# Second attention on fp32r tiles in two 64-row groups, fed image by image; first attention's next scores ahead of its third turn

## The chip, the cores and the metric

One Trainium2 chip, one NeuronCore. The time is the device time of one launch in microseconds; the median of the runs is compared. Engines are called PE (TensorE), ACT (ScalarE), DVE (VectorE), POOL (GpSimd) and SP (SyncE, which here only issues DMAs). Sums over the contraction rows are made on PE, and results land in PSUM, in 8 banks of 512 fp32 columns on 128 partitions.

## The reference, cut to what matters

Input x is (2, 32, 32, 128): two images of 1024 tokens, 128 channels. Four layers follow each other:

```
x = L0(x)   # q,k,v = x@qkv_w+b; 8 heads of 16; 7x7 neighbourhood attention with a relative bias table;
            # out@proj_w+proj_b, times a sigmoid gate, plus x; layer norm
x = L1(x)   # depthwise 3x3 convolution (centre tap zeroed) plus x
x = L2(x)   # q = x@Wq+bq; k, v from the reflect-padded image (3 pixels each side)
            # energy = q.k for every pair; softmax over the 38*38 keys; out = softmax @ v; gamma*out + x
x = L3(x)   # AFNO: 2-D FFT, block MLP, soft shrink, inverse FFT; Galerkin attention; MLP 128-1024-128 with gelu
```

A padded key equals an inner key, so L2 is computed over 1024 keys, with the values and the softmax sum weighted by how often each token occurs (1, 2 or 4 times: the constant `mult`).

## The kernel before, in words

Activations lie as 128 channels by 2048 tokens, in four tiles of 512 (tiles 0 and 1 are image 0). Every engine has one stream of instructions in program order, written out by hand; semaphores (`sem(name)`) are counted up by the producer and waited for by the consumer.

**First attention (L0).** 32 units of work: an 8x16 block of queries, four heads. In step s of the loop at L684 PE turns (transposes) the softmax weights of unit s-1 in 2 or 3 blocks of keys (`l0_turn`), multiplies unit s-2 with its values (`l0_values`), makes the scores of unit s+1 (`l0_scores`, 4 matmuls on 16 rows each) and does one side job in bank 7 (`l0_job`: the projections and values of image 1, then gate, denominators and the norm of image 0). 16 units (0 to 7 and 16 to 23) have a third turn, in bank 4 again; it stands behind the values and ahead of the scores. ACT takes the step in the order: exponential of head 0, turned block 0, head 1, turned block 2, head 2, the side job's result of the step before, head 3 (L1124). The next side job of PE waits for that result.

**Between the attentions.** Denominators and output projection of image 1, its gate and norm, the convolution of image 0 (5 taps on PE as matmuls with diagonal matrices, `kd`, 4 on DVE) and then of image 1, the projections to q and k (`project`), the values, and for q and k a split into three bf16 parts (`split` on ACT, DVE and POOL). The parts are stored to DRAM (`store_parts`) and loaded into `stk` (`load_stack`): 96 rows hold six products of a part of q with a part of k, so that one bf16 matmul makes fp32 scores. A stack holds one image and one group of four heads, 4 stacks in 3 buffers.

**Second attention (L2).** Eight blocks n (image, head group, half of the queries). First pass: 16 units a block (128 queries, one head, 1024 keys, 2 matmuls into two banks); DVE reduces each to the row maximum (L1426). DVE then splits the maxima in two bf16 parts, PE turns them, DVE copies them to `mt`, and 4 DMAs write them as rows 96 and 97 of the q stack (`maxima`, L474). Second pass: 32 units a block (`l2_second`: 128 keys by 512 queries of a head, 98 rows, so that score minus maximum comes out), ACT's exponential (L1165), and per four of them the values, `l2_values`: 4 fp32 matmuls on 32 columns each, into bank 7. First-pass units of block n+1 stand between second-pass units of block n, spread by a counter:

```
upto = min(U2 + LEAD2 + (s + 1) * U2 // NCH, NB2 * U2)
while h != 1 and issued < upto and (issued % U2 < U2 - 1 or 4 * s + h >= last_unit + MAX_DELAY):
```

The first pass uses banks 0 to 3 in pairs, the second 4 to 6, the values 7. The last block has no first pass beside it. After L2 the kernel goes on with L3, which the change does not touch.

## Time and profile before

| | |
|---|---|
| median of 2 runs | 630.21 us (629.80 to 630.62) |
| the profiled execution's own time | 630.15 us |
| its span | 628.0 us |
| busy: PE, DVE, ACT, POOL | 537.1, 387.8, 356.7, 38.6 us |
| granted TensorE clock, mean over the span | 0.926 |

The span is what the trace covers; the profiled execution took 2.15 us more than it. Busy time of an engine is the union of its instructions. PE records matmuls (an fp32 matmul is two records), and PEld the weight loads, which overlap them. [...]

### The profile page before, as it was taken

To read this page: it belongs to the slowest core of one execution; us is meant where nothing else is said; L and a number is where in the kernel's file an instruction comes from. 1 tells how busy PE (TensorE), PEld (TensorE's weight loads), DVE (VectorE), ACT (ScalarE), POOL (GpSimd) and SP (SyncE) were. 2 spreads that over 40 slices of the span, in tenths; PEclk is the share of its full clock that TensorE was granted. 3 is DMA by queue.
4 is the path that set the end of the run, shared out by engine and by line. 5 is a ranking of instruction groups with operands and counts; after the bars stand their busy time and mean duration, and the time that the engine had idled before them with its cause. 6 is when DMAs were issued, how large, how long until landed. Compare 5 with 4: busy or idle time off the path is not lost.

```text
span 628.0 us, 9303 instructions
## 1 busy us (share of the span) xinstructions
PE 537.1 (86%) x3532; PEld 265.3 (42%) x3532; DVE 387.8 (62%) x719; ACT 356.7 (57%) x705; POOL 38.6 (6%) x47
## 2 busy tenths in 40 slices
PE   5889988898979552999999999998988987667997
PEld 2655664554425000223223222222474474543886
DVE  2456554365546571887888888810645646866986
ACT  2677777677254101377777777788855535405553
POOL 5000000021014002000000000002100000000000
PEclk9999999999989655699999999999997999879999
DMA  8600000000018996000430000000000000000000
GB/s 306 250 2 2 1 3 2 1 2 1 0 53 136 117 176 199 1 1 2 64 39 2 2 1 2 2 1 2 0 2 1 1 1 2 1 0 1 0 34 34
DMA packets 8276, 22.65 MB, mean 36 GB/s; under 512 B 1698, under 2 KB 5026, under 8 KB 7074
## 3 DMA queue, kind: packets, MB, share of 16 engines
q1 hardware_dynamic: 8232, 22.06, 15.2%
q8 instruction: 28, 0.46, 0.3%
q14 instruction: 16, 0.13, 0.1%
HBM read 17.80 MB, written 4.19 MB: 35 GB/s over the span
## 4 chain that ended last, share of the span: by engine, by line
PE 68%; ACT 12%; DVE 7%; DMA 6%; SPq 3%; issue 2%; POOL 0%; ACTq 0%
PE ps L392 62%; PE ps L570 5%; DMA scr<-r_o 3%; SPq L445 3%; ACT r_p L1062 2%; DMA r_stk<-mt 2%; ACT r_p L1054 2%; DVE mx L1426 2%; ACT r_p L1026 1%; ACT r_p L1028 1%; ACT r_p L1165 1%; DVE r_p L1500 1%; DVE r_prt L1494 1%; DMA xt<-in_xT 1%; DVE r_prt L1504 1%
## 5 line engine op out<-in xcount | busy, mean ns | idle before, releaser
L392 PE MATMUL ps<-r_stk 98*128 98x512 bf16 (+3 forms) x768 | 162.7, 410 | 29.2 <-DMA r_stk<-mt 16.0
L1165 ACT ACTIVATE r_p<-ps 128x512 f32<-128x512 f32 x256 | 132.6, 624 | 90.9 <-PE ps L392 90.1
L1426 DVE TENSOR_REDUCE mx<-ps 128x1 f32<-128x1024 f32 x128 | 151.0, 1220 | 50.3 <-PE ps L392 50.2
L392 PEld LDWEIGHTS ps<-r_stk 98*128 98x128 bf16 (+2 forms) x768 | 53.1, 127 | 160.6 <-issue 42.2
L392 PE MATMUL ps<-r_p,r_v 128*32 128x512 f32 (+3 forms) x832 | 81.1, 483 | 0.9 <-ACT r_p L1165 0.9
L1351 DVE CUSTOM_DVE_ANT_0 r_p<-ps,r_tab 128x209 f32<-128x209 f32 (+1 forms) x128 | 45.0, 401 | 32.1 <-PE ps L392 32.1
L1054 ACT ACTIVATE r_p<-r_p,mx 128x209 f32<-128x209 f32 (+1 forms) x128 | 58.0, 485 | 2.9 <-DVE mx L1351 2.9
L1062 ACT ACTIVATE r_p<-ps 95x512 f32<-95x512 f32 (+2 forms) x48 | 28.5, 594 | 33.6 <-PE ps L570 33.6
L570 PE MATMUL ps<-cst,r_p 128*95 128x128 f32 (+2 forms) x320 | 44.8, 280 | 2.0 <-ACT r_p L1054 1.1
L570 PEld LDWEIGHTS ps<-cst,r_p 128*95 128x95 f32 (+2 forms) x320 | 36.3, 151 | 18.7 <-ACT r_p L1054 9.2
L1359 DVE COPY r_p<-ps 95x512 f32<-95x512 f32 (+1 forms) x32 | 22.0, 686 | 24.5 <-PE ps L570 24.5
L1250 ACT ACTIVATE r_stk<-ps,vec 128x512 f32<-128x512 f32 x32 | 22.1, 691 | 21.8 <-PE ps L392 21.8
L392 PEld LDWEIGHTS ps<-r_p,r_v 128*32 128x32 f32 (+3 forms) x832 | 17.9, 109 | 23.3 <-issue 11.6
L1284 DVE TENSOR_TENSOR r_stk<-r_o,r_stk 128x512 f32<-128x512 f32 x12 | 10.2, 899 | 28.1 <-ACT r_stk L1017 28.1
L392 PE MATMUL ps<-xt,w 128*128 128x512 f32 (+1 forms) x40 | 19.2, 666 | 9.0 <-DMA xt<-in_xT 5.9
L392 PE MATMUL ps<-r_o,cst 128*128 128x512 f32 x40 | 20.8, 650 | 3.5 <-ACT r_stk L1105 2.8
L1548 DVE TENSOR_TENSOR hidlo<-r_stk,hidhi 128x512 fp32r<-128x512 f32 x32 | 22.2, 693 | 1.1
L392 PE MATMUL ps<-r_stk,r_tab 64*128 64x384 f32 (+1 forms) x96 | 20.7, 550 | 1.9 <-DVE r_stk L1450 1.9
L392 PE MATMUL ps<-cst,r_stk 128*32 128x64 f32 (+5 forms) x392 | 19.1, 256 | 1.2 <-issue 1.2
L1291 DVE SCALAR_TENSOR_TENSOR r_p<-ps,vec,r_p 128x512 f32<-128x512 f32 x14 | 10.5, 751 | 13.8 <-ACT r_p L1028 13.7
L392 PE MATMUL ps<-w,x 128*114 128x128 f32 (+1 forms) x112 | 15.2, 282 | 4.0 <-ACT r_v L1048 1.8
L392 PEld LDWEIGHTS ps<-cst,r_stk 128*32 128x32 f32 (+3 forms) x392 | 17.1, 128 | 3.0 <-issue 2.0
(185 smaller groups left out, 667.1 us busy)
## 6 DMA issues: line engine op xcount, KB each, us to landing
r_stk<-scr SPq DMA_DIRECT2D x48, 128.0 KB, 8.3
r_tab<-in_tab SPq DMA_DIRECT2D x4, 836.0 KB, 13.8
r_tab<-in_w SPq DMA_DIRECT2D x1, 2688.0 KB, 16.6
scr<-r_prt SPq DMA_DIRECT2D x4, 384.0 KB, 3.1
scr<-r_o SPq DMA_DIRECT2D x4, 384.0 KB, 17.4
cst<-in_cst SPq DMA_DIRECT2D x1, 1124.5 KB, 18.4
r_tab<-in_tab SPq DMA_DIRECT2D x2, 532.0 KB, 7.4
...
```

The lines of the kernel that those rows point to most:

```text
L392: return nc.tensor.matmul(out, lhsT, rhs, start=start, stop=stop, **kw)
L445: sp.dma_start(stk[HD * r:HD * (r + 1), s, a].rearrange("p h n -> p (h n)"), src).then_inc(sem(f"stk{layer}_{b}"), 16)
L570: last = nc.tensor.transpose(ps[0:n, 4 + kb % 2, C * h:C * (h + 1)], score[:, u % 2, h, o:o + n], ident)
L1054: nc.scalar.activation(score[:, u % 2, h, 0:n], score[:, u % 2, h, 0:n], ACT.Exp, bias=mx[:, HG * (u % 2) + h:HG * (u % 2) + h + 1], scale ...
L1062: nc.scalar.activation(pt[0:n, 3 * (u % 2) + kb, :], ps[0:n, 4, :], ACT.Copy).then_inc(sem("ptA"), 1)
L1165: nc.scalar.activation(pa2[:, u % 12, :], ps[:, l2_bank(u), :], ACT.Exp).then_inc(sem("exp2"), 1)
L1250: nc.scalar.activation(hidraw[:, cnt % GRING, :], ps[:, cnt % 6, :], ACT.Gelu, bias=vv(f"bup{cnt % FF}")).then_inc(sem("gelu"), 1)
L1291: v.scalar_tensor_tensor(t1s(k, t), centred, vv(g), rss(k, t), ALU.mult, ALU.mult).then_inc(sem("ng"), 1)
L1351: v.tensor_tensor_reduce(score[:, u % 2, h, 0:n], ps[:, h, 0:n], table(rb, half, HG * g + h), -1.0, 3.0e38, ALU.add, ALU.min, mx[:, i:i + ...
L1359: v.tensor_copy(pt[0:n, 3 * (u % 2) + 1, :], ps[0:n, 5, :]).then_inc(sem("ptD"), 1)
L1426: v.tensor_reduce(mx[:, 4 * h + qt:4 * h + qt + 1], ps[:, bank:bank + 2, :], AXIS.XY, ALU.max)\
L1548: v.tensor_tensor(hidlo[:, s, :], hidraw[:, g, :], hidhi[:, s, :].bitcast(F32), ALU.subtract).then_inc(sem("hidlo"), 1)
```

## The change

1. **Tiles of the second attention.** q and k of two heads stand in one tile, `stkr`, in fp32r: head e of a pair in rows 64e to 64e+47, as three copies of 16 rows of which one holds the low part and the others the high part. They are made by the projection itself with weights that repeat each head's columns three times (`triple`), so there are 16 projections of 128 rows by 1024 tokens (`project2`, 32 fp32 matmuls of 512 columns) where there were 8 of 512 tokens. The low part comes off by ACT (`xb` or `lw`), POOL (`lowr`) and DVE or POOL. No part goes through DRAM any more.
2. **First pass.** A unit is now a pair of heads, 128 queries, half of the keys: 2 matmuls, one in each 64-row group, into the two banks; DVE reduces it to two maxima. There are 16 a block as before.
3. **Maxima.** DVE joins the halves (`mm16`), writes the negative maxima in two parts into a zeroed tile `zmaxr`, PE turns it with 8 transposes, and DVE adds the result onto the q tile (rows 48 and 49 of each group), 1024 columns.
4. **Second pass.** A unit reads 50 rows of one 64-row group; neighbouring units lie in different groups in turn.
5. **Image by image.** Only image 0 is convolved and (for its first head group) projected ahead of the attention. What image 1 still needs (output projection `heads`, `centre`, `variance`, `conv`, `values`) and the other projections (`proj` 4 to 15) are entries of one list, `l2_order`, between the first-pass units. Each takes the place of a unit in the ring of two bank pairs. The list up to entry `before[u]` is issued ahead of second-pass unit u, in even steps over 28 of a block's 32 units.
6. **First attention.** In a step with a third turn the next scores stand ahead of it. POOL normalises heads 4 to 7 in place of DVE; ACT's copy of the identity to bf16 is gone.

```diff
+L2_JOBS = {(0, 2): ("heads", 0), (0, 5): ("proj", 4), (0, 8): ("centre", 0), (0, 11): ("proj", 5), (0, 14): ("variance", 0),
+           (1, 0): ("proj", 6), (1, 3): ("proj", 7), (1, 8): ("conv", 0),
+           (2, 2): ("values", 1), (2, 4): ("proj", 8), (2, 8): ("proj", 9), (2, 12): ("proj", 10), (3, 2): ("proj", 11),
+           (4, 2): ("proj", 12), (4, 6): ("proj", 13), (4, 10): ("proj", 14), (4, 14): ("proj", 15)}
...
+    for n in range(2 * NB):
+        for r in range(16):
+            order.append(("first", n, r))
+            if n and r == 1:
+                order.append(("max", n - 1, 0))
...
+        a = at["max", n, 0] + 1
+        b = at["max", n + 1, 0] + 1 if n + 1 < 2 * NB else a
+        before += [a + min((k + 1) * (b - a) // 28, b - a) for k in range(32)]
...
                 if s > 1:
                     l0_values(s - 2)
+                if s + 1 < NU:
+                    l0_scores(s + 1)
                 if s <= NU and len(BLOCKS[unit(s - 1)[1]]) == 3:
                     l0_turn(s - 1, 2)
-                if s + 1 < NU:
-                    l0_scores(s + 1)
                 l0_job(s)
...
+            def l2_first(n, r, bank):
...
+                for e in range(2):
+                    rows = slice(64 * e, 64 * e + PARTS)
+                    last = mm(ps[:, bank + e, :], stkr[rows, b % 3, 0, pr, q0:q0 + 128], stkr[rows, b % 3, 1, pr, tile(kh)])
+                last.then_inc(sem("s1_2"), 1)
...
-                mm(ps[:, l2_bank(u), :], stk[0:K2_L2, b % 3, 1, h, 128 * c:128 * c + 128],
-                   stk[0:K2_L2, b % 3, 0, h, tile(qh)]).then_inc(sem("s2_2"), 1)
+                pr, rows = h // 2, slice(64 * (h % 2), 64 * (h % 2) + PARTS + 2)
+                mm(ps[:, l2_bank(u), :], stkr[rows, b % 3, 1, pr, 128 * c:128 * c + 128],
+                   stkr[rows, b % 3, 0, pr, tile(qh)]).then_inc(sem("s2_2"), 1)
...
+            for u in range(32 * NB2):
+                while issued < before[u]:
+                    l2_entry(issued)
+                    issued += 1
+                l2_second(u)
+                if u % 4 == 3 and u > 4:
+                    l2_values(u // 4 - 1)
...
+            def maxima(n):
...
+                v.tensor_tensor(mm16[:, :], m[:, 0:16], m[:, 16:32], ALU.max).then_inc(sem("m16"), 1)
...
+                v.tensor_scalar(zr[:, :, PARTS], mm16[:, :], -1.0, None, ALU.mult).then_inc(sem("zhi"), 1)
...
+                v.scalar_tensor_tensor(zr[:, :, PARTS + 1], mm16[:, :], -1.0, z[:, :, PARTS], ALU.mult, ALU.subtract).then_inc(sem("zmax"), 1)
...
+                    v.tensor_reduce(mx[:, o:o + 2], ps[:, bank:bank + 2, :], AXIS.X, ALU.max).then_inc(sem("p1"), 1)
...
+                    v.tensor_tensor(stkr[:, b % 3, 0, :, tile(qh)], ps[:, bank:bank + 2, :], stkr[:, b % 3, 0, :, tile(qh)].bitcast(F32), ALU.add).then_inc(sem("p1"), 1)
...
+                    g.tensor_scalar(lowr[:, :], xb[:, i % 2, :], vv(("ls_q", "ls_k")[a]), None, ALU.mult).then_inc(sem("low2p"), 1)
...
+                    g.tensor_tensor(stkr[:, b % 3, a, pr, :], xb[:, i % 2, :], lowr[:, :].bitcast(F32), ALU.subtract).then_inc(sem("sp2p"), 1)
```

PE's order in one step of the first attention that has a third turn; first before, then with the change (`ps<-r_p,r_v` with 32x128 are the values, `cst,r_p` with 76x128 the third turn, `r_stk` the next scores, `w,x` the side job, `cst,r_p` with 95x128 the next step's turns):

```order
L392 MATMUL ps<-r_p,r_v 32x128 x12
L570 MATMUL ps<-cst,r_p 76x128 x4
L392 MATMUL ps<-r_stk 128x266 x4
L392 MATMUL ps<-w,x 114x128 x4
L570 MATMUL ps<-cst,r_p 95x128 x8
```

```order
L425 MATMUL ps<-r_p,r_v 32x128 x12
L425 MATMUL ps<-r_stk 128x266 x4
L562 MATMUL ps<-cst,r_p 76x128 x4
L425 MATMUL ps<-w,x 114x128 x4
L562 MATMUL ps<-cst,r_p 95x128 x8
```

The four scores have moved ahead of the four transposes of the third turn; nothing else in the step has moved.

PE's order from the end of the first attention to the start of the second pass, before (`r_o,cst` are the denominators, `pad,r_v` the convolution, `x,w` and `w,x` projections and values, `r_stk` with 128x512 the scores, `identb` the turned maxima):

```order
L392 MATMUL ps<-r_o,cst 128x512 x4
L392 MATMUL ps<-pad,r_v 128x512 x10
L392 MATMUL ps<-r_stk,w 128x512 x4
L392 MATMUL ps<-x,w 128x512 x2
L392 MATMUL ps<-x,cst 128x512 x2
L392 MATMUL ps<-r_p,cst 128x512 x2
L392 MATMUL ps<-x,w 128x512 x2
L392 MATMUL ps<-pad,r_v 128x512 x10
L392 MATMUL ps<-x,w 128x512 x4
L392 MATMUL ps<-w,x 128x128 x16
L392 MATMUL ps<-r_stk 128x512 x32
L756 MATMUL ps<-identb,mcat 32x128
```

and with the change (`stkr` are the scores of both passes, `zmaxr` the turned maxima):

```order
L425 MATMUL ps<-r_o,cst 128x512 x4
L425 MATMUL ps<-pad,r_v 128x512 x10
L425 MATMUL ps<-x,w 128x512 x8
L425 MATMUL ps<-w,x 128x128 x8
L425 MATMUL ps<-stkr 128x512 x6
L425 MATMUL ps<-r_o,w 128x512 x4
L425 MATMUL ps<-stkr 128x512 x6
L425 MATMUL ps<-x,w 128x512 x2
L425 MATMUL ps<-stkr 128x512 x6
L425 MATMUL ps<-x,cst 128x512 x2
```

Ten matmuls of the convolution, the norm of image 1 and half of the values have left the stretch ahead of the first scores, and three more such jobs follow the rows shown before the maxima are turned.

PE's order around the maxima in a block without jobs, before and with the change (`r_p,r_v` with 32x512 are the values):

```order
L392 MATMUL ps<-r_stk 128x512 x3
L756 MATMUL ps<-identb,mcat 32x128
L392 MATMUL ps<-r_stk 128x512 x3
L392 MATMUL ps<-r_p,r_v 32x512 x4
L392 MATMUL ps<-r_stk 128x512 x8
```

```order
L425 MATMUL ps<-stkr 128x512 x7
L757 MATMUL ps<-cst,zmaxr 128x128 x8
L425 MATMUL ps<-stkr 128x512
L425 MATMUL ps<-r_p,r_v 32x512 x4
L425 MATMUL ps<-stkr 128x512 x4
L425 MATMUL ps<-r_p,r_v 32x512 x4
L425 MATMUL ps<-stkr 128x512 x8
```

Behind the turn there now stand six second-pass units (1, 4 and the first of the 8) and two sets of values (4 matmuls each) before the next first-pass pair; before, first-pass matmuls stood right behind the turn.

## Rows read from the trace of the kernel before

**Rows 1.** Busy time by stage; after the colon the stretch's length, then each engine's.
```profile
core 0: us, PE busy (x) PEld busy (x) DVE busy (x) ACT busy (x) POOL busy (x), PEclk, DMA share, GB/s
0.00:156.30 156.30, 130.05 (x1372) 82.57 (x1372) 77.85 (x307) 105.85 (x230) 18.24 (x30) 0.99 0.15 57
156.30:210.80 54.50, 43.76 (x115) 20.37 (x116) 28.22 (x40) 21.91 (x46) 9.92 (x10) 0.91 0.42 69
210.80:247.50 36.70, 16.56 (x34) 2.08 (x33) 20.62 (x20) 0.00 (x0) 0.00 (x0) 0.50 0.93 189
247.50:411.00 163.50, 161.42 (x858) 46.23 (x859) 134.45 (x130) 114.04 (x218) 3.81 (x4) 0.96 0.08 11
411.00:436.30 25.30, 23.13 (x141) 5.17 (x138) 0.39 (x3) 23.07 (x46) 0.56 (x1) 1.00 0.01 1
```

**Rows 2.** The critical chain, one step of the first attention (start, us, what).
```profile
93.84 0.80 PE ps L392 x24
94.64 0.58 PE ps L570 x4
...
95.24 0.59 ACT r_p L1062
95.83 0.41 ACT r_p L1054
96.24 0.58 ACT x L1090
...
96.86 1.13 PE ps L392 x2
```

**Rows 3.** The critical chain between the attentions' scores, its two longest pieces.
```profile
207.22 18.15 DMA scr<-r_o
...
233.49 13.94 DMA r_stk<-mt
```

**Rows 4.** Timeline of TensorE (start, us, instructions), 156 to 180 us.
```profile
161.43 8.75 PE L392 MATMUL ps<-pad,r_v 128*128 128x512 f32 x20
170.01 3.60 PE L392 MATMUL ps<-r_stk,w 128*128 128x512 f32 x8
```

**Rows 5.** Groups by line and form: busy us, mean ns, idle before.
```profile
L392 PE MATMUL ps<-w,x 128*128 128x128 f32 x32 | 4.2, 281 | 0.0
...
L1426 DVE TENSOR_REDUCE mx<-ps 128x1 f32<-128x1024 f32 x128 | 151.0, 1220 | 50.3 <-PE ps L392 50.2
...
L1275 DVE SCALAR_TENSOR_TENSOR mcat<-mx,mcat 128x16 bf16<-128x16 f32 x8 | 1.4, 175 | 0.3
...
L1598 POOL TENSOR_TENSOR r_stk<-r_o,r_stk 128x512 f32<-128x512 f32 x4 | 5.1, 1273 | 90.1 <-ACT r_stk L1101 90.1
...
L1620 POOL TENSOR_SCALAR r_tab<-r_tab,cst 128x512 f32<-128x512 f32 x2 | 3.1, 1566 | 43.6 <-DMA r_tab<-in_w 43.6
```

**Rows 6.** Timeline of the second pass, one step of four exponentials, 303 to 306 us.
```profile
303.07 1.91 PE L392 MATMUL ps<-r_stk 96*128 96x512 bf16 x8
303.71 2.36 DVE L1426 TENSOR_REDUCE mx<-ps 128x1 f32<-128x1024 f32 x2 [0.19 <-PE ps L392]
303.93 2.07 ACT L1165 ACTIVATE r_p<-ps 128x512 f32<-128x512 f32 x4 [1.15 <-PE ps L392]
...
304.91 1.06 PE L392 MATMUL ps<-r_p,r_v 128*32 128x512 f32 x8
```

**Rows 7.** Timeline of TensorE, matmuls on 64 rows each, spectral MLP.
```profile
479.53 3.18 PE L392 MATMUL ps<-r_stk,r_tab 64*128 64x384 f32 x16
```

**Rows 8.** The critical chain, fp32r matmuls of the last MLP.
```profile
579.16 45.42 PE ps L392 x192
```

**Rows 9.** Timeline: the same two VectorE operations with GpSimd idle, and beside GpSimd.
```profile
156.29 1.04 DVE L1312 TENSOR_SCALAR x<-pad,vec 128x512 f32<-128x512 f32 x2
...
188.04 2.45 POOL L1563 TENSOR_TENSOR r_prt<-r_prt 128x512 bf16<-128x512 f32 x2 [9.04 <-ACT r_prt L1007]
...
188.14 2.63 DVE L1312 TENSOR_SCALAR x<-pad,vec 128x512 f32<-128x512 f32 x2
```

More of the change, by code:

```diff
@@ L38 @@
 NEG = -float(2 ** 100)
[L39 to L43 removed]
+PARTS = 3 * HD
+NPAIR = NH // 2
 QR, QC = 8, 16
@@ L701, in _, with tap @@
             pe.wait_ge(sem("kd"), 9)
[L702 to L714 removed]
+            def tap(t, k, bank):
+                i = PE_TAPS[k]
+                r0 = 16 * (t % 2) + i // 3
+                return mm(ps[:, bank, :], kd[:, i, :], pad[:, t // 2, r0:r0 + 16, i % 3:i % 3 + W], start=k == 0, stop=k == conv_end)
@@ L730, in _ @@
[L730 to L756 removed]
+            pe.wait_ge(sem("lnout"), 2)
@@ L1159, in take2 @@
                 nc.scalar.activation(oraw[:, n // 2, tile(n % 2)], ps[:, 7, :], ACT.Copy).then_inc(sem("accev2"), 1)
+            for e in range(at["max", 0, 0] + 1):
+                l2_entry(e)
             for u in range(32 * NB2):
+                for e in range(before[u - 1] if u else at["max", 0, 0] + 1, before[u]):
+                    l2_entry(e)
                 act.wait_ge(sem("s2_2"), u + 1)
@@ L1609, in _ @@
             residual0(1)
+            for i in range(4, 8):
+                normalised0(i)
+            pool.wait_ge(sem("tt0"), HG * NU)
+            g.memset(zmax, 0.0).then_inc(sem("zero_max"), 1)
             pool.wait_ge(sem("in_cst"), 16)
@@ L1674, in spread, with triple @@
         return out.reshape(w.shape[0], -1)
+    def triple(w):
+        out = np.zeros((w.shape[0], NPAIR, 2, 64), f)
+        for r in range(3):
+            out[..., HD * r:HD * (r + 1)] = w.reshape(w.shape[0], NPAIR, 2, HD)
+        return out.reshape(w.shape[0], -1)
     gate2 = np.zeros((4, C // 4, 4, C // 4), f)
@@ L1695, in pack @@
         v[f"bk0_{g}"] = spread(qkv_b[None, C:2 * C])[:, C * g:C * (g + 1)].T
+    for j, (w_, part) in enumerate((("bq", 2), ("bk", 1))):
+        both = triple(a[f"L2_conv_{w_}"][None])
+        one = np.zeros((C, 1), f)
+        one[[48, 49, 112, 113]] = j
+        low_ = np.zeros((C, 1), f)
+        for e in range(2):
+            low_[64 * e + HD * part:64 * e + HD * (part + 1)] = 1.0
+        v["ls_" + w_[1]] = low_
+        for p in range(NPAIR):
+            col = both[:, C * p:C * (p + 1)].T
+            v[f"{w_}2_{p}"] = np.where(one > 0, one, col)
+            if p < 2:
+                v[f"l{w_}_{p}"] = np.where(low_ > 0, col, 0.0).astype(f)
     for i in range(1, 4):
```

565 lines of the change are left out of this document (299 added, 266 removed).

## Prediction, made before the changed kernel ran

> **What bounds the kernel now.** I read the windows by stage first, then the critical chain, then the timeline inside one step of each stage. The first attention takes 156.3 us, 54.5 us pass until the first row maximum of the second attention is reduced, its first pass takes 36.7 us to the first second-pass score, and the second pass 163.5 + 25.3 us [rows 1]. The remaining 191.7 us (to the span's end at 628.0) the change leaves alone. The second pass is PE's: busy 161.4 of 163.5 us, at the full clock but for its start. [...]
>
> **First attention.** A step's chain is: values 0.80, third turn 0.58, ACT copies it 0.59, exponential 0.41, side job's result 0.58, next side job on PE [rows 2]. The scores run beside ACT's part today, for nothing. Ahead of the third turn they stand on the chain: 4 matmuls of 209 or 266 columns, some 0.5 us (by the group: values at 93.84 to the side job at 96.86 is 3.02 us, of which the chain's pieces explain 2.96, so there is no slack). 16 units have a third turn; in the first of them PE waits for a bank anyway and the scores fill that hole, which gives 0.5 back. 15 x 0.5 - 0.5 = **+7 us**. Ends: 0, if DVE having its scores sooner shortens the loop elsewhere, and 9. The removed identity copy gives 0.2, which I leave in the rounding.
>
> **Up to the first maximum.** Before the first scores PE still has 4 denominators and ten convolution matmuls; these end where they did, at 161.43 + 8.75 = 170.2 [rows 4], and the sum onto x2 some 0.8 later: 171.0. Then come 8 fp32 matmuls for projections at 0.87 (8.75 for ten): 178.0, and 8 of 128 columns for the values at 0.26 (4.2 for the 16 of this form [rows 5], which are x32 records): 180.1. ACT and DVE split the projections behind PE, some 2.6 us for each; the first two are ready by 177.1, the fourth at 180.7, where DVE becomes free. So the first reduction starts at 180.7 in place of 210.8: **-30.1 us**. If the fourth split came first in line with more trouble than this, 2 us are lost.
>
> **First pass.** 16 reductions at 1.18 (151.0 / 128 [rows 5]) and two of the next block, 21.2; the gate product, a copy and the sum onto the q tile, 1024 columns each, about 1.3 (the reduction of as many takes 1.2); three small operations for the maxima at 0.18 each [rows 5] and a little between them, 0.6. That is 25.7 us of DVE. A job takes one of two bank pairs, so DVE idles for the job's PE time less 0.75 (1.18 of the other pair, less the next pair's 0.23 and 0.2 of latency). [...] The DMA waits are gone, but jobs stand in their place.
>
> **A block of the second pass without jobs.** Before: 163.5 / 7 = 23.4 us. PE per four exponentials: 8 matmuls in 1.84 and values until 2.83 have gone [rows 6]. Now a pair in two row groups should take one matmul's time: 8 fp32 matmuls on 64 rows (16 records) end after 3.18 us [rows 7], where one after the other, at 0.875 for 512 columns [rows 4], they would take 8 x 0.66 = 5.2. An fp32r matmul of 512 columns costs 45.42 / 192 = 0.237 [rows 8], so fp32r itself costs nothing against bf16. PE: 16 pairs x 0.25 + 32 x 0.23 + 8 values x 1.0 + 8 transposes 1.1 (four take 0.58 [rows 2]) = 20.5 us. DVE: 16 x 1.18 + 0.6 + 1.3 = 20.8. But they do not run side by side all the time. The turned maxima wait for DVE, and behind them stand six second-pass units and two sets of values before the next pair: 0.23 + 1.0 + 1.3 (the fourth of four units waits for an exponential) + 1.0 + 0.23 = 3.8 us of PE, of which DVE works on some 1.3 + 0.2. From pair to turn DVE needs 14 reductions, the three small operations and one more reduction, 18.3, with 0.45 ahead of it and 1.1 for the turn: 19.8 + 3.8 = **23.6 us**. So the freed PE time is not cashed: DVE's reductions, which the change leaves as they are, and this gap take its place. Three blocks: 70.
>
> **Blocks with jobs.** There PE is nearly full already, so a job costs about its own time. PE's sum for such a block is 20.5 + 0.45 plus its jobs. Block 0: one projection 1.8, convolution 8.8, and DVE's norm and sums of image 1 that the convolution waits for, 3; with a stall or two, 36. Block 1: three projections and the values, 7.5: 30. Block 2: one projection, 24. Block 3: four projections, 7.2: 29.5. The last block, paced by ACT (0.52 for each exponential [rows 6]), 32 of them and the last values: 18.7. Sum 36 + 30 + 24 + 29.5 + 70 + 18.7 = 208 against 188.8: **+19 us**. Ends: +8, if PE never waits (its own work is 184 us, plus the tail), and +28.
>
> GpSimd now does two operations for each of 12 projections, 1024 columns: 2 x 1.57 + 2 x 1.27 = 5.7 us [rows 5], 68 in all. Beside DVE's maxima that is not free: two DVE operations on SBUF took 2.63 us while GpSimd ran two for 2.45, where the same two took 1.04 with GpSimd idle [rows 9]. I count 2 us of this inside the sums for blocks 0 and 3. [...]
>
> [...]
>
> **Sum.** On the span: 628.0 + 7 - 30.1 + 0 + 19 = 623.9; with the 2.15 us around the span 626.1. The profiled execution (630.15) is the median (630.21) within 0.1, so I predict **626 us**. A measurement of this kernel tells about 2%, 12.6 us, from no change.
>
> **Rivals.**
> A, better interlocking. The jobs fit into gaps that I counted as full and the clock stays high in the first pass: -4 there, second pass +11, first attention +4. 628.0 + 4 - 30.1 - 4 + 11 + 2.15 = 611. For it: PE's own work in the second pass is 184 us, 24 less than I forecast for it, so waiting is all that stands between. Against: DVE has no more slack than 2 us a block.
> [...]
> C, GpSimd holds DVE off: 12 small operations of four blocks and the norm of image 1 wait 1.5 us more each on average: 626 + 18 + 2 = 646, slower than now. It decides if the three small operations take over 3 us in blocks 0 to 3 while 0.6 in the others.
> D, the two matmuls of a pair do not overlap (start more than 0.2 us apart): +0.23 x 16 in each of four blocks with jobs and about 1.5 in the others, 626 + 15 + 4.5 = 645. Against it [rows 7].
>
> **How the numbers follow.** Forecast 0.43 (within 2%, but 0.05 of it faster); A 0.26, faster; B 0.13, within 2%; C 0.11 and D 0.07, slower but for 0.02. Faster 0.31, same 0.38 + 0.13 + 0.02 = 0.53, slower 0.16. The range holds the forecast, B and most of A: 609 to 641 us; below it and above it about 0.2 are left.
>
> **What would show it.** Right: the third-turn steps of the first attention last 5.5 us in place of 5.0 and it ends near 163; first reduction near 188; the second pass starts near 225 and lasts 208; blocks without jobs last 23 to 24 us with DVE idle 2 us behind each maximum; the pair's matmuls start within 0.03 us. Wrong: steps of the first attention unchanged; blocks without jobs under 22 us, or a stretch of 0.50 clock inside the second pass beyond its start.

## The result, and the profile after

The changed kernel takes 682.07 us (median of 11 runs, 677.24 to 690.53) beside 633.17 us for the kernel before (10 runs, 628.87 to 639.07). The ratio is 1.0757, 95% interval 1.0705 to 1.0808: slower, and 41 us above the upper end of the range. Here and below the medians count all runs, and the ratios leave out those that fell in a slower state (690.53 us at a clock of 0.893 is one), so that the two can differ by some us. The profiled execution took 686.89 us, its span is 685.0 us, and the mean granted clock, as a share of full speed, 0.902 where it was 0.926.

The windows by stage of the changed kernel, with the columns of [rows 1]. They are the first attention up to its last denominators, the way to the first reduction, the first pass, then the second pass from turn to turn (blocks 0 to 6; blocks 4 and 5 are alike and one is shown), its last block and the rest.

```profile
core 0: us, PE busy (x) PEld busy (x) DVE busy (x) ACT busy (x) POOL busy (x), PEclk, DMA share, GB/s
0.00:181.43 181.43, 146.79 (x1372) 93.19 (x1373) 79.16 (x308) 105.50 (x229) 18.20 (x30) 0.88 0.18 67
181.43:206.51 25.08, 23.86 (x62) 11.17 (x62) 9.91 (x10) 9.76 (x13) 6.38 (x9) 0.91 0.00 0
206.51:248.83 42.32, 32.23 (x70) 11.74 (x70) 25.19 (x25) 7.00 (x7) 17.00 (x7) 0.72 0.00 0
248.83:289.66 40.83, 34.30 (x123) 12.37 (x124) 26.36 (x26) 16.03 (x28) 8.34 (x4) 0.87 0.00 1
289.66:324.56 34.90, 29.52 (x164) 12.05 (x165) 21.39 (x21) 21.57 (x37) 17.52 (x7) 1.00 0.00 1
324.56:356.20 31.64, 28.69 (x140) 10.27 (x140) 20.43 (x21) 18.70 (x34) 5.22 (x2) 0.84 0.00 1
356.20:390.28 34.08, 29.27 (x152) 10.96 (x153) 20.87 (x21) 21.65 (x37) 18.38 (x7) 1.00 0.00 1
390.28:415.32 25.04, 22.30 (x137) 8.53 (x137) 20.44 (x21) 17.44 (x33) 6.24 (x6) 1.00 0.00 1
...
465.31:492.00 26.69, 23.92 (x133) 6.47 (x133) 1.23 (x1) 19.15 (x39) 0.06 (x1) 0.81 0.00 1
```

The first attention has lost most of any single stage: 181.4 us where it took 156.3 [rows 1], with a mean clock of 0.88 instead of 0.99. The second stretch is what the forecast said. The first pass runs at 0.72, blocks 0, 2 and the last at 0.81 to 0.87, blocks 1 and 3 to 6 at the full clock (1.00). In block 4, at the full clock, neither TensorE (22.3) nor VectorE (20.4) fills the 25 us.

One step of the first attention with a third turn, in the critical chain, which answers to [rows 2]:

```profile
27.83 1.13 PE ps L425 x8
28.96 0.87 PE ps L562 x8
29.84 1.46 PE ps L425 x32
31.29 0.58 PE ps L562 x4
...
31.89 0.59 ACT r_p L1083
...
32.79 0.59 ACT r_v L1069
...
33.42 1.13 PE ps L425 x8
```

The values now carry the scores with them (1.46 instead of 0.80), and from side job to side job the step lasts 33.42 - 27.83 = 5.59 us; before it was 4.96. Two steps on, the same pieces while the clock is at 0.50 (from 39.3 to 42.7 us): the turns take 2.02 us instead of 0.87, values and scores 2.07 instead of 1.46.

```profile
39.02 0.38 PE ps L425 x2
...
39.42 2.02 PE ps L562 x8
41.44 2.07 PE ps L425 x32
```

The timeline around the turn that begins block 4:

```profile
389.01 2.35 DVE L1334 TENSOR_REDUCE mx<-ps 128x2 f32<-128x1024 f32 x2
390.28 1.09 PE L757 MATMUL ps<-cst,zmaxr 128*128 128x128 f32 x8 [1.23 <-DVE mx L1334]
390.44 2.38 POOL L1692 TENSOR_TENSOR stkr<-r_prt,lowr 128x1024 fp32r<-128x1024 f32 x1
391.41 1.23 DVE L1340 TENSOR_TENSOR stkr<-ps,stkr 128x1024 fp32r<-128x1024 f32 x1
...
395.32 1.68 PE L425 MATMUL ps<-stkr 50*128 50x512 f32 x8
```

TensorE waits 1.23 us ahead of the turn. VectorE has added the maxima by 392.64 and gets its next pair only in the run of matmuls that starts at 395.32: its next reduction starts at 396.09, 3.45 us later. The two matmuls of a pair, 0.38 to 0.79 us each, do overlap in time: of the 128 pairs in the trace 84 start 0.01 us apart or less, all 18 of the first pass among them, one 0.04, 42 start 0.21 to 0.34 us apart and one 0.59; those 43 stand right behind a second-pass unit.

### The profile page after: what moved, and what is told of

The parts are those of the page before. It is cut to its first block, busy times and chain, and to the rows that moved or that the text cites. A ratio compares the mean times of both kernels' runs of the same rounds, so it can differ in the third digit from the quotient of the medians.

```text
span 685.0 us, 9451 instructions
## 1 busy us (share of the span) xinstructions
PE 578.3 (84%) x3636; PEld 303.2 (44%) x3636; DVE 391.1 (57%) x706; ACT 363.5 (53%) x687; POOL 104.0 (15%) x73
## 3 DMA queue, kind: packets, MB, share of 16 engines
HBM read 11.86 MB, written 1.05 MB: 19 GB/s over the span
## 4 chain that ended last, share of the span: by engine, by line
PE 68%; DVE 15%; ACT 13%; issue 3%; DMA 1%; SPq 0%; ACTq 0%; DVEq 0%
PE ps L425 59%; DVE mx L1334 10%; PE ps L562 6%; ACT r_p L1222 2%; ACT r_p L1075 2%; ACT r_p L1083 2%; PE ps L757 1%; ACT r_p L1047 1%; ACT r_p L1049 1%; DVE r_p L1557 1%; DVE r_prt L1551 1%; ACT r_prt L1197 1%; DMA xt<-in_xT 1%; DVE r_prt L1561 1%; ACT r_stk L1065 1%
## 5 line engine op out<-in xcount | busy, mean ns | idle before, releaser
L1334 DVE TENSOR_REDUCE mx<-ps 128x2 f32<-128x1024 f32 x128 | 150.5, 1218 | 65.7 <-PE ps L425 65.5
L425 PE MATMUL ps<-stkr 50*128 50x512 f32 (+1 forms) x512 | 118.3, 473 | 23.6 <-DVE mx L1334 13.3
L425 PEld LDWEIGHTS ps<-stkr 50*128 50x128 f32 (+1 forms) x512 | 52.6, 193 | 129.4 <-ACT r_p L1222 39.3
L1420 DVE CUSTOM_DVE_ANT_0 r_p<-ps,r_tab 128x209 f32<-128x209 f32 (+1 forms) x128 | 44.9, 401 | 34.4 <-PE ps L562 23.6
L1083 ACT ACTIVATE r_p<-ps 95x512 f32<-95x512 f32 (+2 forms) x48 | 28.5, 593 | 56.9 <-PE ps L562 56.9
L1690 POOL TENSOR_SCALAR lowr<-r_prt,vec 128x1024 fp32r<-128x1024 f32 x12 | 34.1, 2844 | 71.8 <-ACT r_prt L1197 71.8
L425 PE MATMUL ps<-x,w 128*128 128x512 f32 x66 | 39.2, 730 | 5.8 <-DVE mx L1334 3.2
L1307 ACT ACTIVATE r_stk<-ps,vec 128x512 f32<-128x512 f32 x32 | 22.0, 689 | 22.3 <-PE ps L425 21.6
L1197 ACT ACTIVATE r_prt<-ps,vec 128x1024 f32<-128x1024 f32 x12 | 13.4, 1114 | 37.0 <-PE ps L425 37.0
L1647 POOL TENSOR_TENSOR r_o<-r_o,r_stk 128x512 f32<-128x512 f32 x8 | 10.1, 1270 | 132.3 <-ACT r_stk L1122 110.2
L1692 POOL TENSOR_TENSOR stkr<-r_prt,lowr 128x1024 fp32r<-128x1024 f32 x12 | 28.6, 2385 | 1.0
L425 PE MATMUL ps<-xt,w 128*128 128x512 f32 (+1 forms) x40 | 18.9, 661 | 10.5 <-DMA xt<-in_xT 5.5
L425 PE MATMUL ps<-r_stk 16*128 16x266 f32 (+1 forms) x256 | 22.3, 418 | 1.7 <-ACT r_stk L1065 1.7
L425 PEld LDWEIGHTS ps<-x,w 128*128 128x128 f32 x66 | 13.4, 222 | 23.1 <-issue 14.6
## 6 DMA issues: line engine op xcount, KB each, us to landing
r_tab<-in_w SPq DMA_DIRECT2D x1, 2688.0 KB, 10.2
```

Source lines behind the costliest of these rows:

```text
L425: return nc.tensor.matmul(out, lhsT, rhs, start=start, stop=stop, **kw)
L1083: nc.scalar.activation(pt[0:n, 3 * (u % 2) + kb, :], ps[0:n, 4, :], ACT.Copy).then_inc(sem("ptA"), 1)
L1197: nc.scalar.activation(xb[:, i % 2, :].rearrange("p (b n) -> p b n", b=2), ps[:, bank:bank + 2, :], ACT.Identity, bias=vv(f"b{'qk'[a]}2_{2 ...
L1307: nc.scalar.activation(hidraw[:, cnt % GRING, :], ps[:, cnt % 6, :], ACT.Gelu, bias=vv(f"bup{cnt % FF}")).then_inc(sem("gelu"), 1)
L1334: v.tensor_reduce(mx[:, o:o + 2], ps[:, bank:bank + 2, :], AXIS.X, ALU.max).then_inc(sem("p1"), 1)
L1420: v.tensor_tensor_reduce(score[:, u % 2, h, 0:n], ps[:, h, 0:n], table(rb, half, HG * g + h), -1.0, 3.0e38, ALU.add, ALU.min, mx[:, i:i + ...
```

## The experiments

Every kernel ran in rounds against the kernel before. The table has the stages of the profiled executions in us, each of one execution. A block of the second pass goes from its turn to the next, block 0 from its first second-pass unit.

| | forecast | changed | k2 | k4 | k14 |
|---|---|---|---|---|---|
| first attention | 163.3 | 181.4 | 159.8 | 159.3 | 158.5 |
| to the first reduction | 24.4 | 25.1 | 24.4 | 24.3 | 24.6 |
| first pass | 37.2 | 42.3 | 41.1 | 41.1 | 36.4 |
| block 0 | 36 | 40.8 | 39.3 | 39.2 | 39.1 |
| block 1 | 30 | 34.9 | 39.1 | 33.5 | 32.6 |
| block 2 | 24 | 31.6 | 27.3 | 29.2 | 25.7 |
| block 3 | 29.5 | 34.1 | 34.1 | 31.2 | 31.2 |
| blocks 4, 5, 6 | 70 | 75.0 | 75.0 | 71.4 | 71.0 |
| last block | 18.7 | 26.6 | 27.4 | 20.4 | 20.4 |
| rest | 191.7 | 193.1 | 191.5 | 191.4 | 190.9 |
| span | 623.9 | 685.0 | 659.1 | 641.0 | 630.3 |

**The order in the first attention, alone (k1) and taken back (k2).**

```diff
@@ k1: the kernel before
-                if s <= NU and len(BLOCKS[unit(s - 1)[1]]) == 3:
-                    l0_turn(s - 1, 2)
                 if s + 1 < NU:
                     l0_scores(s + 1)
+                if s <= NU and len(BLOCKS[unit(s - 1)[1]]) == 3:
+                    l0_turn(s - 1, 2)
```

k2 is the reverse in the changed kernel.

> The kernel before with one edit: the next scores ahead of the third turn. Theory T1 (the scores lengthen the chain of a step, and the longer step leaves TensorE idle often enough that its clock falls): steps with a third turn go from 4.95 to 5.6 us, stretches at the 0.50 level appear inside the first attention, the denominators start 18 to 26 us later than at 156.3, total 648 to 658 us (ratio 1.03 to 1.04). Rival R1 (the order costs its chain alone, the clock losses of the changed kernel come from another part of the change): 15 x 0.63 = 9 us, granted clock 0.99 in the first attention, total 641 to 643 us.

Measured: 649.56 us (647.39 to 662.35, 4 runs), ratio 1.0181 (1.0081 to 1.0281); the medians are 15 us apart, the ratio alone makes it 11.5.

> The changed kernel with the scores put back behind the third turn. T1: first attention back at 156 to 157 us with a clock of 0.99, the rest as in the changed kernel, total 682 - 25 = 657 us. R1: the chain alone comes back, total 672 us, stretches at 0.50 stay inside the first attention.

Measured: 661.22 us (656.80 to 661.67), ratio 1.0348 (1.0278 to 1.0419). The windows of k1 and of k2 up to the denominators:

```profile
0.00:176.30 176.30, 141.67 (x1373) 89.42 (x1373) 77.92 (x307) 105.69 (x230) 18.24 (x30) 0.91 0.14 51
```

```profile
0.00:159.80 159.80, 135.23 (x1372) 84.99 (x1372) 77.86 (x307) 105.44 (x229) 18.24 (x30) 0.96 0.20 75
```

Alone the order costs 20.0 us in the stage, and taken back it returns 21.6 us there and 21 us of the total. The chain explains 15 x 0.63 (5.59 against 4.96) = 9.5. In k1 four stretches at 0.50, together 30.7 us, lie inside the first attention; in the kernel before there was one of 3.4. R1 falls by the stage (20.0 us for its 9) and by the clock (0.91 for 0.99), not by the total: k1's median is at the low end of what T1 said, but its ratio is below T1's 1.03. k2's total is 4 us above T1's: its first attention ended 3.5 us later than before's, with 13.6 us at 0.50 in it.

**Matmuls that nobody needs, in the waits (k5).**

```diff
@@ k1_swap_alone
                 if s <= NU and len(BLOCKS[unit(s - 1)[1]]) == 3:
                     l0_turn(s - 1, 2)
+                    if s > 2 and (s - 1) % 4:
+                        at = 256 * unit(s - 1)[3] + 128 * ((s - 1) // 2 % 2)
+                        for _ in range(4):
+                            mm(ps[:, 6, at:at + 128], ident, ident)
```

> As k1_swap_alone (the kernel before with the scores ahead of the third turn), and behind the third turn TensorE does four 128-column fp32 matmuls of the identity with itself into a part of bank 6 that the next values overwrite; nobody reads or waits for them, and they stand where TensorE waits for ScalarE's two operations (some 1.5 us a step; they take about 1.0). 12 of the 16 steps have them. T1 (idle time lowers the clock, and that is what the order costs beyond its chain): stretches at 0.50 in the first attention shrink from four (30.7 us) to 7 us or less, the denominators start at 166 to 168 instead of 176.3, total 8 to 10 us under k1_swap_alone. Rival R1b (the clock falls with the step's length or at random, not with idle time): half-clock stretches of 20 us and more stay, the added work takes its own time, denominators at 176 to 182.

Measured: 645.44 us (644.60 to 646.12), ratio 1.0220 (1.0164 to 1.0275).

```profile
0.00:171.30 171.30, 146.22 (x1460) 97.75 (x1460) 77.84 (x307) 105.70 (x230) 18.25 (x30) 0.95 0.14 52
```

In the profiled executions the stage is 5 us shorter with more work on TensorE, the clock 0.95 instead of 0.91, the half-clock time 17 instead of 30.7 us. That speaks for T1's mechanism and is half of what was expected. In the total it can't be told: the ratios of k1 and k5 overlap, and k5's is not the lower one. So that the order lowers the clock is shown by k1 and k2; that idle time is what lowers it is supported here, not settled.

**The same in the first pass (k3).**

```diff
@@ k2_swap_undone, l2_first
-                for e in range(2):
+                for e in (0, 1) * (3 if n == 0 or n == 1 and r < 2 else 1):
```

> As k2_swap_undone, and every pair of first-pass matmuls up to the second of block 1 is issued three times into the same two banks (the last writes the same sums; some 0.5 us more work on TensorE for each, beside a reduction of 1.2 us). Theory T2 (TensorE's idle time in the first pass holds its clock at 0.50, and the jobs in the ring pay for it): the clock stays at 1.00 from the first reduction on, the jobs take half as long, first reduction to first second-pass score falls from 42.3 to 32 to 35 us although more is computed; total 7 to 12 us under k2_swap_undone. Rival R2 (the clock falls for another reason, or the first pass is bound by the hand-over between engines): clock 0.50 as before, the three pairs then take 1.4 us, and the first pass lasts 43 to 48 us.

Measured: 657.34 us (652.87 to 662.78), ratio 1.0280 (1.0189 to 1.0371). The first pass in k2, and in k3 with block 0 behind it:

```profile
184.22:225.33 41.11, 29.13 (x70) 10.92 (x70) 25.29 (x25) 7.00 (x7) 17.00 (x7) 0.83 0.00 0
```

```profile
187.19:223.56 36.37, 30.68 (x138) 13.94 (x138) 25.44 (x24) 6.77 (x7) 17.06 (x7) 1.00 0.00 1
223.56:263.84 40.28, 34.22 (x124) 12.57 (x124) 25.89 (x26) 16.24 (x28) 8.35 (x4) 0.87 0.00 0
```

With twice the matmul records the first pass is 4.7 us shorter, at 1.00 throughout. T2 holds for the clock; the gain is smaller than expected (36.4 us, not 32 to 35). Block 0 then has 10.2 us at 0.50 where k2 had 6.8, and gives back 1 us. The totals alone, with overlapping intervals, would not tell the two apart.

**The spread over the units (k4), and with the order put back in (k11).**

```diff
@@ k2_swap_undone, l2_order
-        before += [a + min((k + 1) * (b - a) // 28, b - a) for k in range(32)]
+        before += [a + min((k + 1) * (b - a) // 31, b - a) for k in range(32)]
```

> As k2_swap_undone, with the first-pass list spread over 31 of 32 units instead of 28, so that three units fewer stand between the turned maxima and the next first-pass pair. Theory T3 (a block without jobs is VectorE's, and lasts its 21.6 us of work plus its idle time behind the turn): that idle time falls from 3.45 to about 1.9 us, blocks without jobs from 25.0 to 23.5, total 8 to 11 us under k2_swap_undone. Rival R3 (another wait takes its place: the next block's first second-pass unit must wait for the sum onto the q tile, 1.23 us, right behind the turn, and TensorE's clock or the exponentials lose): blocks stay within 0.4 of 25.0, total within 3 us.

Measured: 642.90 us (639.38 to 646.79, 10 runs), ratio 1.0155 (1.0117 to 1.0192): 18 us under k2 by the medians and by the spans, twice what T3 said, and 12 by the ratios. Behind the turn of k4's block 4 the timeline shows VectorE's wait shrunk to 0.88 us:

```profile
358.88 1.23 DVE L1340 TENSOR_TENSOR stkr<-ps,stkr 128x1024 fp32r<-128x1024 f32 x1
...
360.98 2.36 DVE L1334 TENSOR_REDUCE mx<-ps 128x2 f32<-128x1024 f32 x2 [0.88 <-PE ps L425]
```

Block 1, block 5 (one without jobs) and the last block, in k2 and then in k4:

```profile
264.65:303.73 39.08, 33.91 (x164) 13.72 (x165) 21.37 (x21) 21.58 (x37) 17.53 (x7) 0.87 0.00 1
390.20:415.23 25.03, 22.30 (x136) 8.52 (x137) 20.44 (x21) 17.44 (x33) 0.00 (x0) 1.00 0.00 1
440.18:467.60 27.42, 24.99 (x133) 7.29 (x133) 1.23 (x1) 19.20 (x39) 0.00 (x0) 0.76 0.00 1
```

```profile
263.87:297.40 33.53, 29.15 (x164) 12.02 (x164) 22.24 (x21) 21.68 (x37) 17.55 (x7) 1.00 0.00 1
381.11:404.48 23.37, 21.86 (x137) 8.57 (x137) 20.53 (x21) 17.23 (x34) 0.00 (x0) 1.00 0.00 1
429.14:449.60 20.46, 17.33 (x122) 4.97 (x122) 1.23 (x1) 17.40 (x36) 0.01 (x1) 1.00 0.01 2
```

VectorE's wait behind the turn fell by 2.6 us and the block without jobs by 1.6, to about what T3 said (block 6 takes 24.7). What T3 lacked is in blocks 1 and the last, together 12.5 us shorter. In the last block TensorE waits 1.83 us ahead of the turn instead of 2.49; k2 had 13.7 us at 0.50 around that turn, k4 none, and three units fewer are left to do. In block 1, k2 had 10.2 us at 0.50 behind the turn and k4 none, but TensorE's wait ahead of that turn is 1.05 us in both. The changed kernel, whose second attention is k2's, had its stretch behind the turn of block 2 instead. The turns of blocks 1 and 2, first in the changed kernel, then in k2:

```profile
289.66 1.09 PE L757 MATMUL ps<-cst,zmaxr 128*128 128x128 f32 x8 [1.04 <-DVE mx L1334]
...
324.56 1.09 PE L757 MATMUL ps<-cst,zmaxr 128*128 128x128 f32 x8 [1.82 <-DVE mx L1334]
```

```profile
264.65 1.25 PE L757 MATMUL ps<-cst,zmaxr 128*128 128x128 f32 x8 [1.05 <-DVE mx L1334]
...
303.73 1.09 PE L757 MATMUL ps<-cst,zmaxr 128*128 128x128 f32 x8 [1.80 <-DVE mx L1334]
```

The waits are the same and only one of the two turns loses clock, not the same one. Blocks 1 and 2 together take 66.5 us in the changed kernel, 66.4 in k2 and 62.7 in k4. So 3.7 us of the two came with the spread, and the rest of the difference in block 1 is where a stretch at 0.50 happened to fall, which no run explains.

> The changed kernel itself (scores ahead of the third turn) with the spread over 31 units, which is k4_spread_31 with the order of the first attention put back in. If the two parts add up: 682 - 18 = 664 us, with the first attention's end at 176 to 182 us and blocks without jobs at 23.4. If they do not (the clock in the second pass hangs on what went before): over 670 or under 658.

Measured: 666.92 us (660.79 to 671.65), ratio 1.0478 (1.0398 to 1.0558): within what was expected if the two parts add up. Blocks without jobs took 23.4 us, the first attention 184.5 at a clock of 0.86, more than the 176 to 182 expected.

**What a job in the ring costs (k6), a later turn (k8).** k6 gives the convolution one bank pair and sends first-pass pairs through the other between its taps; by the edit these are three, not the four of the expectation, since the first two taps stay together. k8 moves one entry.

```diff
@@ k4_spread_31, l2_order
+            if taps_left:
+                order.append(taps_left.pop(0))
...
-                order += [(kind, i, k) for k in range(len(PE_TAPS) if kind == "conv" else 1)]
+                order += [(kind, i, k) for k in range(2 if kind == "conv" else 1)]
+                if kind == "conv":
+                    taps_left = [(kind, i, k) for k in range(2, len(PE_TAPS))]
...
@@ k8 instead: k4_spread_31, l2_order
-            if n and r == 1:
+            if n and r == 2:
                 order.append(("max", n - 1, 0))
```

> As k4_spread_31, and between the five taps of image 1's convolution, which hold one of the two bank pairs, stand four first-pass pairs that all go through the other bank pair. Theory T4 (a job in the ring costs VectorE's idle time, not only TensorE's work: 8.9 us idle at the convolution, after which TensorE waits through 7 reductions): that idle time falls to about 4, block 0 goes from 41.6 to 36 or 37 us, total 4 to 6 us under k4_spread_31. Rival R4 (blocks with jobs are TensorE's own work): block 0 stays at 40 to 42 us.

Measured: 644.60 us (642.34 to 645.46), ratio 1.0196 (1.0122 to 1.0269). T4 falls: VectorE's one idle time of 8.9 us becomes four of 1.0 to 2.6, together 7.6, block 0 goes from 39.2 to 38.0 (from turn to turn, as the expectation counts, from 41.6 to 40.4), and the total is no lower than k4's. R4 holds: that block hangs on TensorE's work more than on the ring.

> As k4_spread_31, and the turned maxima stand behind the third instead of the second first-pass pair of the next block. Theory T5 (in a block without jobs TensorE, busy 21.9 of 23.4 us, loses its 1.2 us ahead of the turn, where it waits for VectorE's maxima and one reduction): blocks without jobs last 22.3 to 22.8 us, total 4 to 7 us under k4_spread_31. Rival R5 (VectorE bounds the block, and the wait only moves behind the turn): blocks stay at 23.2 to 23.6, total within 2 us.

Measured: 648.82 us (648.08 to 652.72), ratio 1.0286 (1.0218 to 1.0354). A block without jobs takes 23.0 us for 23.4, between T5 and R5, but block 3 loses 2.2 us and a stretch of 3.4 us at 0.50 comes back in the last block. The total is 6 us worse; in the profiled executions, 5.9 us apart, 2.9 of that lie in the first attention and behind the second, whose instructions are the same.

**GpSimd's hold on VectorE (k9, k12).** In k4, the timeline ahead of block 2's turn:

```profile
293.38 2.36 POOL L1692 TENSOR_TENSOR stkr<-r_prt,lowr 128x1024 fp32r<-128x1024 f32 x1
...
293.97 1.81 DVE L1318 TENSOR_TENSOR mm<-mx 128x16 f32<-128x16 f32 x1
...
297.40 1.09 PE L757 MATMUL ps<-cst,zmaxr 128*128 128x128 f32 x8 [2.68 <-DVE mx L1334]
```

```diff
@@ k9: k4_spread_31, L2_JOBS
-           (2, 2): ("values", 1), (2, 4): ("proj", 8), (2, 8): ("proj", 9), (2, 12): ("proj", 10), (3, 2): ("proj", 11),
-           (4, 2): ("proj", 12), (4, 6): ("proj", 13), (4, 10): ("proj", 14), (4, 14): ("proj", 15)}
+           (2, 2): ("values", 1), (2, 4): ("proj", 8), (2, 7): ("proj", 9), (2, 10): ("proj", 10), (3, 2): ("proj", 11),
+           (4, 2): ("proj", 12), (4, 6): ("proj", 13), (4, 9): ("proj", 14), (4, 12): ("proj", 15)}
```

> As k4_spread_31, with four projections earlier in the list (of block 2's first pass: 9 at pair 7 and 10 at pair 10 instead of 8 and 12; of block 4's: 14 at 9 and 15 at 12 instead of 10 and 14), so that GpSimd is done with them when VectorE joins the maxima. Nothing else moves. Theory T6 (rival C of the prediction in one place: VectorE's 128x16 tensor_tensor took 1.81 us at 293.97 and ended with GpSimd's tensor_tensor of 293.38 to 295.74; TensorE then waited 2.68 us ahead of the turn and its clock fell for 6.8 us): the operation takes 0.18 in all eight blocks, no stretch at 0.50 behind the turn of block 1, block 2 lasts 25 to 26 instead of 29.2 us, total 3 to 6 us under k4_spread_31 (640 or less where that gave 643). Rival R6 (the operation is short again, but the stretch at 0.50 stays, since the wait ahead of the turn is mostly that for the reduction): block 2 at 28 to 29, total within 2 us.

Measured: 643.14 us (639.43 to 645.39), ratio 1.0161 (1.0103 to 1.0219), no gain in the total, and the trace says why. Block 2 fell to 25.9 us at a clock of 1.00. But projection 15 now hit VectorE in block 3:

```profile
350.43 2.36 POOL L1692 TENSOR_TENSOR stkr<-r_prt,lowr 128x1024 fp32r<-128x1024 f32 x1
...
351.01 1.81 DVE L1318 TENSOR_TENSOR mm<-mx 128x16 f32<-128x16 f32 x1
...
352.85 0.63 DVE L1324 TENSOR_SCALAR zmaxr<-mm 128x16 fp32r<-128x16 f32 x1
...
354.89 1.09 PE L757 MATMUL ps<-cst,zmaxr 128*128 128x128 f32 x8 [3.12 <-DVE mx L1334]
```

and the loss with its half-clock stretch moved to the next two blocks, 33.2 and 26.0 us where k4 had 31.2 and 23.4. An accident, but a clear pair: the same operation, in two kernels, in two blocks, ends within 0.05 us of GpSimd's tensor_tensor, TensorE waits 2.68 and 3.12 us ahead of the turn, and the clock falls behind it both times (299.0 in k4, 355.9 in k9, 6.8 us each).

> As k4_spread_31, with projections 9 and 10 alone moved (to pair 7 and pair 10 of block 2's first pass); 14 and 15 stay where they were, since moving them to 9 and 12 made VectorE's operation in block 3 take 1.81 us and cost 4.6 us in blocks 3 and 4. T6: the operation takes at most 0.45 us in every block, block 2 25.9 us as in k9_pool_clear, blocks 3 and 4 31.2 and 23.4 as in k4_spread_31, no stretch at 0.50 between 245 and 440 us, total 3 to 5 us under the 643 of both, 638 to 640 us. Rival R7 (a stretch at 0.50 that is avoided comes back elsewhere): 642 to 644.

Measured: 641.88 us (636.61 to 643.81), ratio 1.0102 (1.0047 to 1.0157). The operation takes 0.43 us at most, block 2 is 25.9, blocks 3 and 4 are as in k4; a stretch of 3.4 us at 0.50, which T6 excluded, stands at the last block's turn (429.0). The 3.8 us of blocks 1 and 2 show in the profile; the total lies at R7's edge, and its interval overlaps that of k4. In the profiled execution the first attention happened to take 162.8 us instead of 159.3, with the same instructions.

**Versions put together (k7, k10, k13, k14, k15).** Their edits are those shown above: k7 is k6 with k3's pairs; k10 is k9 with k3's pairs and three of k5's matmuls in 12 of the steps 18 to 32, those without a third turn too; k13 is k12 with k6's and k3's edits; k14 spreads over 32 units; k15 carries k3's edit up to pair 8 of block 1.

> As k6_conv_mixed, and each first-pass pair up to the second of block 1 is issued three times, as in k3_pairs_thrice. T2: first pass 36.4 instead of 41.1 us, total 4 to 6 us under k6_conv_mixed, about 633 us, which is the kernel before within its uncertainty. R2: no difference in the total, since the clock that is kept here is lost again in block 0.

Measured: 641.99 us (639.39 to 643.65), ratio 1.0162 (1.0095 to 1.0229): 2.6 under k6 where 4 to 6 were expected; block 0 and the last block give part back, the latter with a stretch at 0.50.

> As k9_pool_clear, with the thrice issued first-pass pairs of k3_pairs_thrice, and with three idle matmuls of 128 columns (as in k5_swap_filled) behind the next scores in the steps 18 to 32 of the first attention. If T1, T2 and T6 are each right, the first attention loses its stretches at 0.50 at 108 to 128 us and ends at 155 to 157 instead of 159.3, the first pass lasts 36.4 instead of 41.1 us, and the total is 6 to 9 us under k9_pool_clear, 629 to 634 us: level with the kernel before. Rival R7 (the chip gives back only part: a clock kept in one stage is lost in the next): total within 3 us of k9_pool_clear.

Measured: 640.77 us (633.16 to 647.39, 10 runs), ratio 1.0067 (1.0014 to 1.0121). Beside k9 the medians are 2.4 us apart, as R7 said, and the ratios 6, as the other side said. The first pass lasts 36.3 us as expected. Whether the matmuls added in the first attention help stays open: the profiled execution, with 162.9 us there and a stretch of 10.2 us at 0.50, was one of the longer ones of this kernel.

> As k12_two_moved, with the convolution's taps mixed with first-pass pairs as in k6_conv_mixed (1.2 us in block 0) and the pairs of the first pass issued three times as in k3_pairs_thrice (4.7 us in the first pass). If all three hold together: 633 to 636 us, ratio to the kernel before 1.000 to 1.007, so the image-by-image order is then level with the kernel before. R7: 637 to 641, since the start of block 0 falls back to 0.50 for longer (6.8 us and 3.4 us there in k7_mixed_thrice).

Measured: 637.46 us (630.93 to 641.94, 12 runs), ratio 1.0066 (1.0027 to 1.0106): the median is in R7's range, the ratio at the upper end of the other.

> As k13_all_three, with the list spread over all 32 units, so that the turned maxima stand ahead of the last unit of a block. T3: the idle time of VectorE behind the turn shrinks by another 0.3 us or so a block, total 1 to 3 us lower. R3: the next block's first unit now waits for the sum onto the q tile (TensorE idle 1 us and more behind the turn, in every block), total 3 to 7 us higher.

Measured: 633.01 us (629.21 to 640.84, 12 runs), ratio 0.9977 (0.9935 to 1.0018): level with the kernel before, and the lowest of the runs with the new second attention. R3 falls, and T3's 1 to 3 us are passed. Blocks without jobs stay at 23.4. Against k13's profile block 1 is 0.4 us shorter, block 6 0.5 and the last 1.3 (no stretch at 0.50 in it); the rest are the first attention (3.4) and what follows the second (1.5), whose instructions are the same.

> As k14_spread_32, with the first-pass pairs of block 1 issued three times up to the one ahead of the convolution (nine instead of two of them). T2, carried on: TensorE stands idle 1.3 to 2.1 us at a time around 219 and 230 us and the clock is at 0.50 for 10.2 us in block 0; with the waits filled, the stretch around 233 goes, that at 220 stays (its wait of 1.32 us for the sum onto the q tile isn't filled), block 0 41.5 to about 40, total 1 to 2 us lower, 631 us or a ratio of 0.995. Rival R8 (in block 0 TensorE is the bound apart from those two waits, so each added pair costs its own 0.5 us): block 0 at 42 to 44, total 1 to 3 us higher.

Measured: 637.48 us (632.15 to 644.90, 12 runs), ratio 1.0047 (1.0006 to 1.0089). Block 0 in k14 and in k15:

```profile
219.44:258.53 39.09, 34.72 (x135) 12.44 (x136) 25.94 (x26) 17.88 (x32) 8.34 (x4) 0.87 0.00 0
```

```profile
219.01:261.07 42.06, 39.05 (x164) 15.69 (x164) 26.14 (x26) 18.10 (x32) 8.37 (x4) 0.84 0.00 1
```

TensorE's busy time grows by 4.3 us and the block by 3.0 (from turn to turn from 41.5 to 44.5); the clock does not rise. T2 carried on falls. R8 is right about the direction, and the loss is larger than it said.

## Why the prediction was wrong

It was wrong: 682 us for 626, slower where "within 2%" was likeliest. Two steps of it failed above all. In the first attention the 7 us priced the longer chain and put the loss of clock at nothing; the order cost 21.6 us there by k2. In the second pass, forecast at 208 us, a job was priced at about its own time and the waits at some 1.5 us a block, with nothing for lost clock and for the five units that stand behind the last turn; 243 us came. The table of stages gives the errors: +18.1 first attention, +0.7 up to the first reduction, +5.1 first pass, +35 second pass (243.0 for 208), +1.4 the rest (the forecast's column adds up to 0.9 more than its sum, which was rounded).

**First attention, "15 x 0.5 - 0.5 = +7 us".** The mechanism of the chain was right and shows as forecast: the scores lie on it, a step lasts 5.6 us. Two sizes were off. The step grew by 0.63, not 0.5, since the values are followed by the full 0.66 of the scores: 9.5 us. The larger one is not in the sum at all: with the longer steps the clock falls (0.91 in k1 where it was 0.99), and beyond the chain that is 10.5 us in k1 and 12.1 of the 21.6 that k2 gives back in the stage. The remaining 3.5 us of the changed kernel's 25.1 stay when the order is taken back, and are no more than the same instructions vary by. That TensorE's idle time is what lowers the clock is likely (k5, 0.95 for k1's 0.91), not shown. The profile had a warning: the one stretch at 0.50 inside the stage of before (3.4 us, from 108.3). The sum let the clock of the first attention stand, although rival A weighed the clock for the first pass.

**"Up to the first maximum", -30.1 us.** Right: 24.4 us were forecast between the last denominators and the first reduction, 25.1 came. The DMA waits are gone, the longest of them 18.15 us [rows 3], and this is what the change earns.

**First pass, 37.2 us.** The sum's 0 stands for 37.2 us where the kernel before took 36.7. No run shows this term: it rests on 11.5 us of idle time for VectorE beside 25.7 of work, the author's estimate like its bounds of -4 (rival A's) and +8. 42.3 came, inside the bounds (33 to 45): VectorE was busy 25.2 us and idle 17.1. Rival B, the clock at 0.50 through the first pass and into the second, came in part: 23.9 of the 42.3 us were at 0.50, a mean of 0.72. At 1.00 (k3) the first pass lasts 36.4 us, with VectorE idle for 10.9.

**A block without jobs, 23.6 us.** 25.0 came. The working saw the six units behind the turn, yet counted 2 us of idle time for VectorE where 3.45 came. With the gap closed (k4) such a block takes 23.4, which is what it took before: here TensorE is busy 21.9 us, where 20.5 were worked out, and VectorE 20.5.

**"Blocks with jobs: a job costs about its own time", 119.5 us for four.** 141.4 came. What failed is what stood beside TensorE's work. For blocks 1 and 3 the sum had 28.5 and 28.2 us of TensorE's work and 1.5 and 1.3 beside it; TensorE was busy 29.5 and 29.3 at the full clock and stood idle 5.4 and 4.8. For block 0 it had 31.6 of work, 3 of VectorE's and "a stall or two" of 1.5; TensorE was busy 34.3 of 40.8 us, 10.2 of them at 0.50, which swells the busy time (in the first attention eight records of the turns took 2.02 us at 0.50 and 0.87 at 1.00), and k6 and k15 say that this block hangs on TensorE. Block 2 had 10.2 us at 0.50 too. Of the 21.9 us over the forecast 12.8 are gone in k14 (the four blocks take 128.6 there, and the idle time of blocks 1 and 3 is 2.6 and 2.0), with the spread, the two moved projections and the mixed convolution. The other 9.1 stay open: no run divides them.

**Last block, 18.7 us.** 26.6 came. The turn stands five units ahead of the block's start, which the working had noted for the others and left out here, and the clock was at 0.50 for 10.2 us. In k14 20.4 are left.

**The rivals.** A (611) did not come. B came in part in the first pass; that the clock would fall again in the middle of the second pass it did not say, and the prediction's own list had that as a sign of being wrong. C was right in mechanism and wrong in extent: not 12 operations by 1.5 us, a size that was the author's estimate, but one of 0.94 and one of 0.42 in the changed kernel, where only four of its 24 small operations met a GpSimd operation at all, and one of 1.81 in k4. Without it (k12) TensorE waits 1.06 us ahead of that turn instead of 2.68 and block 2 is 3.3 us shorter; the other half of that goes with the clock behind the turn. In k4 the operation and GpSimd's tensor_tensor beside it ended together. Beside GpSimd's tensor_scalar, in the changed kernel, VectorE's operations did not last to its end:

```profile
387.51 2.84 POOL L1690 TENSOR_SCALAR lowr<-r_prt,vec 128x1024 fp32r<-128x1024 f32 x1 [2.41 <-ACT r_prt L1197]
...
388.23 0.42 DVE L1318 TENSOR_TENSOR mm<-mx 128x16 f32<-128x16 f32 x1
...
388.90 0.19 DVE L1326 SCALAR_TENSOR_TENSOR zmaxr<-mm,zmaxr 128x16 fp32r<-128x16 f32 x1
```

Both VectorE operations read SBUF alone, two operands each, and by this profile neither was held to GpSimd's end at 390.35; the first took 0.42 us for the 0.18 it takes with GpSimd idle, the second its usual 0.19. The sum onto the q tile, which reads PSUM and one SBUF tile, took its usual 1.23 us at 391.41 beside GpSimd's tensor_tensor from 390.44 to 392.82. D fell in the first pass, where all pairs start within 0.01 us, and came in part behind it: 43 of 128 pairs start over 0.2 us apart. No run says what they cost.

So of the 49 us by which the changed kernel is slower, 21 are the order in the first attention, 18 the spread of the list, and 10 more were found in the clock of the first pass (4.7 us in the profiles) and in blocks 1 and 2 (4.4), with the place of two projections, the mixed convolution and the last unit of the spread. By the ratios these are 26, 12 and 11 us. Without them the new second attention is level with the old one: 30 us of DMA waits saved, and a second pass that is 31 us longer (220 for 188.8 in k14), with work in it that had stood ahead of it.
